# One more pair of blocks in flight between the first and the second products of the experts

## What was changed

The loops of TensorE, VectorE and ScalarE take the first products of a pair one turn earlier: in turn n they now work on `pair_x(n + 3)` and `pair_up(n + 2)`, where they worked on `pair_x(n + 2)` and `pair_up(n + 1)`; `pair_h(n)` and the second products stay where they were. The split of h into its two parts moves with the first products, and stands behind `pair_h(n)` in VectorE's loop. The functions themselves, the buffers, the banks and SyncE's loop are the same, and no operation is added.

```diff
--- before.py
+++ after.py
@@ -771,12 +771,14 @@
             eng.wait_ge(slots_step, 4 * NG)
             eng.wait_ge(blocks_step, 8 * NSEG)
             pair_up(0)
+            pair_x(2)
+            pair_up(1)
             for n in range(NPAIR + 1):
+                if n + 3 < NPAIR:
+                    pair_x(n + 3)
+                beside(SLOTS * n)
                 if n + 2 < NPAIR:
-                    pair_x(n + 2)
-                beside(SLOTS * n)
-                if n + 1 < NPAIR:
-                    pair_up(n + 1)
+                    pair_up(n + 2)
                 beside(SLOTS * n + 1)
                 if n < NPAIR:
                     pair_h(n)
@@ -1250,16 +1252,18 @@
                 if (c := unit_place(slot, 11)) is not None:
                     add_x(c)
 
-            pair_up(0)
-            pair_split(0)
+            for n in range(2):
+                pair_up(n)
+                pair_split(n)
             for n in range(NPAIR + 1):
                 beside(SLOTS * n)
-                if n + 1 < NPAIR:
-                    pair_up(n + 1)
-                    pair_split(n + 1)
+                if n + 2 < NPAIR:
+                    pair_up(n + 2)
                 beside(SLOTS * n + 1)
                 if n < NPAIR:
                     pair_h(n)
+                if n + 2 < NPAIR:
+                    pair_split(n + 2)
                 beside(SLOTS * n + 2)
             c = len(UNIT_PAIR) - 1
             for k in range(TOPK):
@@ -1488,14 +1492,18 @@
             pair_x(1)
             pair_up(0)
             pair_split(0)
+            pair_x(2)
+            pair_up(1)
+            pair_split(1)
             for n in range(NPAIR + 1):
+                if n + 3 < NPAIR:
+                    pair_x(n + 3)
+                beside(SLOTS * n)
                 if n + 2 < NPAIR:
-                    pair_x(n + 2)
-                beside(SLOTS * n)
-                if n + 1 < NPAIR:
-                    pair_up(n + 1)
-                    pair_split(n + 1)
+                    pair_up(n + 2)
                 beside(SLOTS * n + 1)
+                if n + 2 < NPAIR:
+                    pair_split(n + 2)
                 beside(SLOTS * n + 2)
                 if n >= 1:
                     pair_y_out(n - 1)
```

## The computation

```python
x = L0_attn_x                                   # (2, 2048, 256)
xn = _layernorm(x)
s = recurrent branch(xn)                        # h = tanh(h @ A.T + u_t) along 2048 steps, then Wo, gate, residual

scores = sigmoid(xt @ gate_w.T)                 # xt: (4096, 256)
_, idx = lax.top_k(scores + gate_b, 4)
w = take_along_axis(scores, idx); w = w / sum(w) * 2.5
comb = zeros((4096, 16)).at[arange(4096)[:, None], idx].add(w)

def expert_body(y, (w13_e, w2_e, c_e)):
    gate, up = split(xt @ w13_e.T, 2)           # 256 -> 2 x 128: the first products
    h = silu(gate) * up
    return y + c_e[:, None] * (h @ w2_e.T)      # 128 -> 256: the second products
y = sum over the 16 experts + the shared expert
g = silu(y)
out = x + s * g
```

## Where the time went without the edit

| what | before |
|---|---|
| time, median of 3 runs | 796.51 us (792.24 to 799.97) |
| the profiled execution's own time | 792.19 us |
| its span | 790.3 us |
| TensorE busy (matmul) | 439.0 us, 56% |
| TensorE weight loads | 319.6 us, 40% |
| VectorE busy | 321.3 us, 41% |
| ScalarE busy | 290.6 us, 37% |
| GpSimd busy | 257.9 us, 33% |
| mean granted TensorE clock | 0.765 of full |
| share of the chain that ended last: TensorE, VectorE, ScalarE | 28%, 21%, 8% |
| the same chain: another core or an unknown queue, issue, DMA | 25%, 11%, 5% |

### Profiler output for the unedited kernel

One profiled execution on the slowest core, in us unless ns is written; L12 is line 12 of the kernel. 1 busy time (PEld: TensorE's weight loads), 2 busy tenths in 40 slices (PEclk: granted clock), 3 DMA queues, 4 the chain that ended last, 5 costly groups with the idle time before them and its releaser, 6 DMA issues.

```text
span 790.3 us, 11874 instructions
## 1 busy us (share of the span) xinstructions
PE 439.0 (56%) x3772; PEld 319.6 (40%) x3772; DVE 321.3 (41%) x925; ACT 290.6 (37%) x542; POOL 257.9 (33%) x286
## 2 busy tenths in 40 slices
PE   0332456334113758998416299779883977753231
PEld 0221234221001447987205188457772755531110
DVE  6760283620003645332102045447531544455546
ACT  3500333320004236665204178446762644431111
POOL 3077000177770000000772500330024123356772
PEclk9996687575555879999757699889995978875555
DMA  8942279243220123544434366555564555544542
GB/s 292 301 154 101 61 245 338 75 139 107 101 105 1 40 74 102 154 134 125 151 133 125 109 187 189 174 173 185 170 200 128 174 154 167 167 135 139 142 142 88
DMA packets 95756, 116.21 MB, mean 147 GB/s; under 512 B 9809, under 2 KB 85202, under 8 KB 95698
## 3 DMA queue, kind: packets, MB, share of 16 engines
q1 hardware_dynamic: 81728, 81.29, 32.8%
q0 software_dynamic: 12288, 33.57, 13.5%
q10 hardware_dynamic: 1682, 0.59, 0.3%
HBM read 55.12 MB, written 60.16 MB: 146 GB/s over the span
## 4 chain that ended last, share of the span: by engine, by line
PE 28%; another core or an unknown queue 25%; DVE 21%; issue 11%; ACT 8%; DMA 5%; SPq 0%; DVEq 0%; ACTq 0%
PE bank L644 9%; DVE xn_parts L1210 5%; PE bank L667 5%; PE bank L461 4%; PE bank L564 2%; DMA xn_parts<-in_x 2%; DMA w_stage<-x_slots 2%; DVE mix_sb L1012 2%; PE bank L550 2%; DVE xn_f L1168 2%; PE bank L657 2%; ACT xn_f L1439 1%; ACT w_all L1324 1%; DVE stats L796 1%
## 5 line engine op out<-in xcount | busy, mean ns | idle before, releaser
L428 POOL DMA_INDIRECT x_slots<-xn_parts,slot_u x128 | 125.9, 984 | 283.8 <-PE bank L461 140.4
L446 POOL DMA_INDIRECT xn_parts<-y_slots,slot_u x128 | 125.8, 983 | 234.2 <-DVE xn_parts L1210 127.5
L644 PE MATMUL bank<-w_all,xn_f 128*128 x1038 | 147.2, 293 | 27.9 <-issue 16.7
L644 PEld LDWEIGHTS bank<-w_all,xn_f 128*128 128x128 f16 x1038 | 104.5, 105 | 52.6 <-issue 36.1
L1168 DVE SCALAR_TENSOR_TENSOR xn_f<-bank,xn_f 128x256 f32<-128x256 f32 x88 | 36.9, 419 | 201.6 <-ACT xn_f L1439 185.4
L1431 ACT ACTIVATE xn_f<-bank 128x1024 f16<-128x1024 f16 x88 | 88.2, 1004 | 38.4 <-remote 22.3
L667 PE MATMUL bank<-w_all,sh_silu 128*128 x519 | 80.4, 290 | 22.7 <-issue 15.3
L461 PE MATMUL bank<-ident_h,w_stage 128*128 128x128 f16 x692 | 61.7, 231 | 29.6 <-issue 20.7
L1439 ACT ACTIVATE xn_f<-bank 128x256 f32<-128x256 f32 x88 | 33.4, 379 | 86.8 <-remote 59.7
L1453 ACT ACTIVATE xT<-bank 128x512 f32<-128x512 f32 x88 | 50.9, 578 | 38.4 <-remote 29.9
L461 PEld LDWEIGHTS bank<-ident_h,w_stage 128*128 128x128 f16 x692 | 50.2, 104 | 35.5 <-issue 22.6
(11 more groups left out here) (169 smaller groups left out, 516.9 us busy)
## 6 DMA issues: line engine op xcount, KB each, us to landing
w_stage<-x_slots SPq DMA_DIRECT2D x85, 256.0 KB
y_slots<-xT SPq DMA_DIRECT2D x85, 256.0 KB
x_slots<-zero_h SPq DMA_DIRECT2D x1, 10112.0 KB, 33.4
x_slots<-zero_h SPq DMA_DIRECT2D x1, 6016.0 KB, 26.1
w_stage<-in_w13t SPq DMA_DIRECT2D x17, 256.0 KB, 2.7
x_ring<-in_x SPq DMA_DIRECT2D x8, 512.0 KB, 6.7
xn_parts<-in_x SPq DMA_DIRECT2D x16, 256.0 KB
out<-mix_sb SPq DMA_DIRECT2D x16, 256.0 KB
```

Source lines behind the costliest of these rows:

```text
L428: eng.indirect_dma_start(out=x_slots[SEG_REGION[s]], out_offset=bass.IndirectOffsetOnAxis(ap=slot_u[:, n * TOPK + k:n * TOPK + k + 1], axi ...
L446: eng.indirect_dma_start(out=fin_y[:, r, j, k, :], out_offset=None, in_=y_slots[s], in_offset=bass.IndirectOffsetOnAxis(ap=slot_u[:, n * T ...
L644: mm = eng.matmul(gu[:, j * 2 * F:(j + 1) * 2 * F], xg_T[:, n % 2, ((j * 2 + px) * KD + k) * P:((j * 2 + px) * KD + k + 1) * P], w_all[:, ...
```

## Forecast, written ahead of the run

It took TensorE to set the pace at 2.63 us a turn where nothing stalls, with loads coming late after the change; 7 + 31 - 8 = 30 us over 796.5 gave 826 us, between 802 and 852.

## Timing with the edit

New time over old: 1.043, so slower.

| what | before | after |
|---|---|---|
| time, median of 10 runs each on one chip | 791.80 us | 830.27 us |
| ratio to before, 95% interval | | 1.043 (1.038 to 1.048) |
| the profiled execution's own time | 792.19 us | 831.79 us |
| its span | 790.3 us | 829.7 us |
| TensorE busy (matmul) | 439.0 us | 441.3 us |

The kernel became 4.3% slower. The span grew by 39.4 us, and the last store of a pair is 39.2 us later, so nearly all of it arose before that point; what follows the last pair kept its length.

A forecast was written before the change was run, and what follows sets the result against it.

The forecast's parts named there:

- unstalled stretches: Pairs' stage where nothing else stalls: TensorE sets the pace at 2.63 us a turn, with no idle time worth filling.
- come 1.7 to 3.0 us late: SyncE's loads of pairs: issued 1.05 us ahead of use instead of 3.7, taking 2.75 to 4.03 us.
- a loop that closes over two turns: Late load, second products, their store, next load: 0.85 to 1.5 us added to each 2.63 us turn.
- 24 pairs that carry the scan: About 24 pairs taking 3.49 us each: 0.3 us added on each, 7 us.
- 38 us of cost: Late loads in the pairs' stage: 7 us on the pairs with the scan plus 31 us on the others.
- 8 us of gain: Transposes of h on TensorE: about 8 us back of their 15.1 us wait for VectorE.
- the later 64 pairs: Pairs without the scan: some 20 at no cost, 44 at 0.7 us each, 31 us together.
- the 20 pairs taken as free of cost: Some 20 of the 64 pairs without the scan: their late loads hide behind other stalls, adding nothing.
- the 0.7 us that it put on 44: 44 of the 64 pairs without the scan: 0.7 us each, as many turns are longer than 2.63 us.
- The strongest case on the other side: Long turns let loads land in time, the whole VectorE wait goes: 781 us; faster by over 1% had chance 0.07.

## Looking back

### Why the prediction was right

The main cause of the slowdown is that the load of a pair of blocks is issued too late for its new place. The change moves the transposes of a pair one turn forward on TensorE, while SyncE's loop still issues that pair's load behind the store of an older pair. TensorE's wait for those loads rose from 8.8 us in 4 waits to 74.8 us in 45. The changed kernel took 830.3 us where the kernel before took 791.8. With the loads issued one turn earlier and nothing else altered, the changed kernel took 781.2 us, against 797.8 us for the kernel before run beside it, and waited 10.0 us for loads; with the loads one turn later in the kernel before, that kernel took 856.9 us and waited 70.2 us for loads. That shows the cause from both sides.

Point by point:

- The prediction said that in unstalled stretches TensorE sets the pace at 2.63 us a turn, so that a further pair in flight has little to win there. That held: with its loads issued one turn earlier, the changed kernel took 2.63 us for such a turn too.
- It said that a load, formerly issued 3.7 us ahead of its use, would be issued 1.05 us ahead and, at 2.75 to 4.03 us for a load, come 1.7 to 3.0 us late. Measured: transposes began 2.79 and 2.85 us after the issue of their load, behind waits of 1.53 and 1.64 us, and the mean of the 45 waits is 74.8 / 45 = 1.66 us, just under the low end. The Trainium skill, on the page "DMA: Bandwidth & Descriptors", section "Anatomy of one DMA", gives about 2.0 us that do not depend on the size plus the bytes at 436 GB/s, for transfers issued by GpSimd; for 256 KB that is an estimate of 2.6 us. The trace agrees roughly, at 2.79 to 2.85 us, for transfers that SyncE issued.
- It said that a late load delays the second products and their store, and so the load after it, in a loop that closes over two turns, and adds at least 0.85 us to each turn. Measured in such a stretch: two turns took 7.02 us, 3.51 us each, which is 0.88 us over 2.63, near the low end. One link was a little different. The second products of the late turn ended at 477.77 us, but ScalarE evicted them only at 478.12, since its loop has that eviction behind the split of a newer pair (477.80), which needs the delayed first products; the chain that ended last runs through these.
- It put 0.3 us on each of the some 24 pairs that carry the scan, 7 us in all. Measured there: four turns from 340.41 to 354.65 us before, 3.56 us each, and from 344.15 to 359.32 us after, 3.79 us each. The scatter that waits for the transposes of the 24th pair began at 380.50 us where it was 376.11; it is 4.4 us later although those transposes stand a turn of some 3.5 us earlier in the loop, so some 8 us were lost up to there, an estimate close to the 7 us. The waits for loads up to there are 14.4 us, of which 7.0 are that for the first pair, which the kernel before has too.
- It summed 38 us of cost and 8 us of gain to 30, 3.8% of 796.5. The net was 4.3%, or 34 us of 791.8 (38.5 us between the medians), and both terms were sized too small. The cost of the late loads is the ratio to the kernel before with late loads (1.043) over that with early ones (0.979), which is 1.065, or some 51 us. Less the 8 us up to the 24th pair, that leaves about 43 us for the later 64 pairs, where the prediction had 31. The term that was too mild is the 20 pairs taken as free of cost: 43 us is 0.67 us on every one of the 64, about the 0.7 us that it put on 44, and 35 of the 45 waits for loads, 60.4 us, lie there. How the cost spreads over stalled and unstalled turns was not measured.
- The gain of the deeper order was 14.6 us by the medians of the two kernels with early loads, 8.1 us by their profiled executions, where the prediction took 8 us from the wait of the transposes of h for VectorE alone. In the kernel with late loads that wait fell by 7.3 us (15.1 to 7.8). Between the two with early loads it fell by 13.4 us, and the second products' wait for ScalarE by 11.3 us, a gain that the prediction did not have, while 20 us came back as idle time without a named wait. The mechanism was right; that the sum came so near is in part luck, since the two errors offset each other.
- The strongest case on the other side was that the loads land in time, the whole wait for VectorE goes and the time is 781 us. The loads did not land in time as the change was made; with them made to, it was 781.2 us. That the figures meet is luck: 8.8 us of the wait for VectorE were left, other waits fell, and the kernel before ran at 797.8 us beside it and not at 796.5. The idea of the change was sound, and an unchanged loop on another engine turned it into a loss.

### What to carry to other kernels

When work is moved a turn earlier on the engines that compute, count again, in turns and in microseconds, how far ahead each of its inputs is issued by the engines that were not touched: a queue that waits in order behind a store of an older turn does not move along. Compare that distance with the issue-to-use time of the same transfer in the trace, and look for a loop through the transfer; if it closes over k turns, the turn is at least the loop's length over k. A depth of pipeline is as good as its shallowest stage, so depth is added to the loads first and to the computation after it, and an early load in a pipeline that doesn't need it cost nothing measurable here (0.999, between 0.994 and 1.004).

### What the runs showed of the hardware that had not been expected

While GpSimd issues its indirect transfers, TensorE can be nearly at a standstill for some tens of microseconds, most of it without a wait that the profile names. In the changed kernel GpSimd's last scatter ran from 380.5 to 420.9 us, one transfer in about 1.27 us, and TensorE's timeline there is this (columns as above):

```profile
403.51 1.46 PE L667 MATMUL bank<-w_all,sh_silu 128*128 x6 [9.78 <-issue]
406.87 0.50 PE L461 MATMUL bank<-ident_h,w_stage 128*128 128x128 f16 x3 [1.90 <-DMA w_stage<-x_slots]
408.99 0.27 PE L461 MATMUL bank<-ident_h,w_stage 128*128 128x128 f16 x1 [1.62 <-issue]
411.79 0.26 PE L461 MATMUL bank<-ident_h,w_stage 128*128 128x128 f16 x1 [2.54 <-issue]
413.88 0.27 PE L461 MATMUL bank<-ident_h,w_stage 128*128 128x128 f16 x1 [1.83 <-issue]
```

Transposes of 0.27 us come 2.1 to 2.8 us apart. Elsewhere eight of them take 0.62 us. The scatter by itself is not enough for the standstill: some 7 us after its start, at 387.68 us, eight transposes still took 0.61 us. The kernel before shows the same beside the same scatter (376.1 to about 416.6 us), so it did not come with the change. No run here takes the scatter away, and the cause was not tried.
